# Graph-attention layer, first edge sum: one of two row splits moved from the split stage into the edge sum

## The chip, the cores and the metric

The kernel runs on one core of a Trainium2 chip. The metric is the device time of one execution in microseconds (us). Three runs of the kernel before gave 2064.51, 2064.57 and 2068.5 us; the median is 2064.57 us.

## The reference, cut to what matters

Four rounds of a graph layer and an expert layer work on x with 3327 nodes (padded to 26 tiles of 128) and 128 features. Only the first graph layer is touched by the change:

```python
def _L0_gnn_ref(node_features, adjacency_matrix, W_w, W_b, a_w, a_b):   # H = 8 heads, HD = 16
    h = node_features @ W_w.T + W_b
    h_heads = h.reshape(n, H, HD)
    s_src = jnp.einsum('nhd,d->hn', h_heads, w_src)
    s_dst = jnp.einsum('nhd,d->hn', h_heads, w_dst)
    scores = s_src[:, :, None] + s_dst[:, None, :] + a_b[0]
    scores = jax.nn.leaky_relu(scores, negative_slope=0.2)
    scores = jnp.where(adjacency_matrix[None, :, :] == 0, -1000000000.0, scores)
    attn = jax.nn.softmax(scores, axis=-1)
    h_agg = jnp.einsum('hij,jhd->ihd', attn, h_heads)
    return jax.nn.elu(h_agg.reshape(n, OUT_C) + node_features)
...
x = x + _L0_gnn_ref(_layernorm(x, axis=-1), adj, ...)
```

exp of a leaky ReLU is exp(d) on one side of zero and exp(0.2 d) on the other. So the kernel needs, for each node and head, the row of 16 features and a 1 multiplied by exp(d) (set 0, slope 1.0) and the same multiplied by exp(0.2 d) (set 1, slope 0.2). To multiply them by 0/1 edges in bf16 without loss, each f32 row is split into three bf16 parts that add up to it.

## The kernel before, in words

The program is a row of stages with a barrier of all engines between two of them. Each engine runs its own list of instructions in order; semaphores order the engines among each other. The stages at the start are:

- **Setup** loads weights and x.
- **The norm stage p0** (`norm_project_stage`) normalizes x into K.XN (called `normed` in the trace), transposes it into K.XT (`normed_t`) and projects it into HP, which lies in the buffer A0 (`g_a`). SyncE (SP) issues three adjacency tiles at the start (L317), waits for them, then waits for the row of scores (L321) and stores it (L322).
- **The split stage x0** (`split_stage`) finds the largest score, makes the exponentials on ScalarE (ACT, L493), and then for each of the two sets, in halves of 13 tiles: VectorE (DVE) multiplies HP by the exponential into a full-size f32 buffer V that lies in K.XT (L478, L479); ACT rounds V to bf16 part 0 (L504); DVE subtracts it (L487); ACT rounds the rest to part 1; DVE subtracts again and writes part 2. The parts of both sets lie in XALL (`g_xall`), 6 x 17 columns for each tile and head. Meanwhile SP loads three more adjacency tiles (L443), stores K.XN away (L447), and loads a seventh tile over K.XN when that store is done (L449).
- **The edge sum a0** (`edge_sum_stage`) goes over 26 adjacency tiles. For each, DVE turns int32 edges into bytes in K.EDGE (`make_edges`, L585), ACT copies them into one of two buffers (L559, `a_edges`), TensorE (PE) multiplies them in 26 matmuls with the set-1 half of XALL only (L573) into one of two PSUM banks, and DVE adds the three parts up (L880) into NAT, which lies in K.XT. DVE makes edges two tiles ahead. SP loads one tile after the other into landing places (L544): places 0 to 5 lie in rows of K.EDGE that are not made yet, place 6 in K.XN, place 7 in A0 over HP. A place is loaded again when its tile has become edges; EDGE_PLACES gives the place of each tile. Behind the first of these loads SP stores the whole of XALL to DRAM (L547, `head_parts`).
- **The head loop** reads both sets back from that DRAM copy, one head at a time. So set 0 is read in no other place than the head loop.

All tiles of one adjacency load are 128 x 3328 int32 (1664 KB); XALL is 5304 KB. The order of the work is written out by hand; nothing plans it.

## Time and profile before

| | before |
|---|---|
| median of 3 runs | 2064.57 us |
| the profiled execution, own time | 2063.99 us |
| its span in the trace | 2062.2 us |
| PE busy | 1675.9 us (81%) |
| DVE busy | 1353.9 us (66%) |
| ACT busy | 963.8 us (47%) |
| POOL busy | 414.5 us (20%) |
| mean granted TensorE clock | 0.908 |
| split stage x0 | about 49.5 to 78 us of the span |
| edge sum a0 | about 78 to 206.5 us of the span |

The profiled execution's own time is 1.8 us more than its span. Shares are means over stages with different limits; what the change is worth has to be read in the two stages that it touches, which take about 157 us of the 2062. A granted clock of 1.00 is 2.4 GHz and 0.50 is 1.2 GHz. In the trace "x_ex", "g_c", "x_dm" and "x_pm" are small buffers of the split stage, and a row such as "[0.67 <-PEq L438]" says how long the engine sat idle before the row and what ended that.

### The profile page before, as it was taken

How to read it: one execution, taken by the hardware profiler on the slowest of the kernel's cores; microseconds unless marked ns; L12 is line 12 of the kernel's file. 1: busy time of each engine (PE TensorE's matmuls, PEld its weight loads, DVE VectorE, ACT ScalarE, POOL GpSimd, SP SyncE). 2: the span in 40 equal slices, each digit the busy share in tenths (PEclk: the TensorE clock that was granted, in tenths of full speed). 3: DMA queues.
4: the chain of work that ended last, by engine and by line, in shares of the span. 5: the costliest groups of instructions: out<-in, count | busy, mean ns of one | idle time of the engine just before them, and what ended most of it. 6: DMA issues, size and time to landing. Idle time of an engine off the chain costs nothing. (4 is left out here: it accounts for less than half of the span.)

```text
span 2062.2 us, 32389 instructions
## 1 busy us (share of the span) xinstructions
PE 1675.9 (81%) x10527; PEld 1316.7 (64%) x10528; DVE 1353.9 (66%) x3358; ACT 963.8 (47%) x1124; POOL 414.5 (20%) x439
## 2 busy tenths in 40 slices
PE   4499788888983798669999967993798897799676
PEld 2255455555552686569999966882455676799665
DVE  4754899999998435565666664456424546678747
ACT  1433899999992253433333323331432343665322
POOL 1000000000000347112333345662001001002335
PEclk9699999999996599879999988997897898899888
DMA  4886422222271126740000005652000000400142
GB/s 155 349 319 226 90 60 60 60 60 60 60 129 41 50 70 170 211 130 1 11 10 10 15 17 166 194 179 66 0 0 23 0 0 0 113 12 32 50 112 69
DMA packets 156147, 174.28 MB, mean 85 GB/s; under 512 B 71864, under 2 KB 135426, under 8 KB 151960
## 3 DMA queue, kind: packets, MB, share of 16 engines
q1 hardware_dynamic: 141679, 136.91, 23.1%
q0 software_dynamic: 13808, 33.86, 5.1%
q10 hardware_dynamic: 576, 2.52, 0.3%
q8 instruction: 38, 0.62, 0.1%
q14 instruction: 46, 0.37, 0.1%
HBM read 125.00 MB, written 50.91 MB: 85 GB/s over the span
## 5 line engine op out<-in xcount | busy, mean ns | idle before, releaser
L718 ACT ACTIVATE head_loop_step<-head_loop_scores,head_loop_bigd 128x1664 fp8e4<-128x1664 f32 x232 | 371.0, 1671 | 18.4 <-DVE head_loop_masked L741 16.7
L783 PE MATMUL psum<-head_loop_masked,head_loop_parts 128*102 128x512 fp8e4 (+1 forms) x1664 | 329.4, 350 | 52.4 <-DVE head_loop_masked L741 50.9
L783 PEld LDWEIGHTS psum<-head_loop_masked,head_loop_parts 128*102 128x102 bf16 x1664 | 185.1, 130 | 192.7 <-issue 97.8
L741 DVE TENSOR_TENSOR head_loop_masked<-head_loop_step,edge 128x416 uint32<-128x416 uint32 x416 | 224.7, 584 | 2.2 <-ACT head_loop_step L718 1.9
L760 DVE TENSOR_SCALAR head_loop_step<-head_loop_scores,head_loop_negd 128x1664 uint8<-128x1664 f32 x184 | 198.7, 1080 | 4.4 <-DMA head_loop_scores<-head_scores 4.4
L1192 ACT ACTIVATE cosine_probs<-psum 128x512 f32<-128x512 f32 x169 | 101.0, 598 | 207.8 <-PE psum L1353 206.6
L1376 PEld LDWEIGHTS psum<-g_x,cosine_masked 128*128 128x128 f32 x1352 | 174.2, 191 | 11.6 <-DVE cosine_masked L1226 3.8
L1376 PE MATMUL psum<-g_x,cosine_masked 128*128 128x129 f32 x1352 | 180.3, 276 | 0.2
L1353 PE MATMUL psum<-normed_t,g_qt 128*128 (+1 forms) x684 | 177.3, 383 | 3.8 <-DVEq L1219 3.8
L1226 DVE SCALAR_TENSOR_TENSOR cosine_masked<-edge,cosine_probs 128x512 f32<-128x512 f32 (+1 forms) x169 | 121.5, 719 | 80.0 <-ACT cosine_probs L1192 41.3
L1778 PE MATMUL psum<-g_hp,weighted_weights 128*128 128x129 f32 x1352 | 159.0, 278 | 5.8 <-DVE weighted_weights L1718 5.6
L1778 PEld LDWEIGHTS psum<-g_hp,weighted_weights 128*128 128x128 f32 x1352 | 155.4, 194 | 7.7 <-DVE weighted_weights L1718 7.4
L559 ACT ACTIVATE a_edges<-edge 128x1664 uint16 x52 | 82.6, 1590 | 152.2 <-PE psum L573 144.6
L573 PE MATMUL psum<-g_xall,a_edges 128*128 128x408 bf16 x676 | 124.3, 345 | 30.0 <-ACT a_edges L559 30.0
L333 POOL TENSOR_TENSOR f0p_moments<-f0p_moments,neg_half 128x8 f32<-128x8 f32 (+2 forms) x4 | 5.8, 1446 | 635.0 <-DVE f0p_moments L280 635.0
L1353 PEld LDWEIGHTS psum<-normed_t,g_qt 128*128 128x128 f32 x684 | 117.8, 192 | 13.4 <-DVEq L1219 4.0
L1718 DVE SCALAR_TENSOR_TENSOR weighted_weights<-weighted_scaled,weighted_v,edge 128x1024 f32<-128x1024 f32 (+2 forms) x104 | 108.1, 1081 | 27.1 <-PE psum L1778 14.2
L573 PE MATMUL psum<-g_xs,a_edges 128*128 128x387 bf16 x676 | 114.3, 331 | 14.2 <-ACT a_edges L559 14.2
L1602 ACT ACTIVATE weighted_scaled<-g_scores,weighted_u 128x1024 f32<-128x1024 f32 (+2 forms) x104 | 98.9, 984 | 54.5 <-DVE weighted_weights L1718 54.0
L573 PEld LDWEIGHTS psum<-g_xall,a_edges 128*128 128x128 fp8e4 x676 | 64.7, 96 | 89.3 <-issue 32.0
L573 PEld LDWEIGHTS psum<-g_xs,a_edges 128*128 128x128 fp8e4 x676 | 66.6, 99 | 61.5 <-issue 16.0
L2508 ACT ACTIVATE f1m_hidden<-psum,f1m_w 128x256 f32<-128x256 f32 x132 | 56.3, 474 | 85.1 <-PE psum L2470 85.1
(438 smaller groups left out, 2798.9 us busy)
## 6 DMA issues: line engine op xcount, KB each, us to landing
edge<-in_adj SPq DMA_DIRECT2D x14, 1664.0 KB, 9.6
expert_slots<-zero SPq DMA_DIRECT2D x1, 14784.0 KB, 54.2
head_loop_scores<-head_scores SPq DMA_DIRECT2D x16, 832.0 KB, 4.6
head_loop_parts<-head_parts SPq DMA_DIRECT2D x16, 663.0 KB, 7.5
normed<-in_adj SPq DMA_DIRECT2D x6, 1664.0 KB, 8.5
g_a<-in_adj SPq DMA_DIRECT2D x6, 1664.0 KB, 8.6
f0m_w<-in_f_w SPq DMA_DIRECT2D x25, 257.0 KB, 3.0
head_parts<-g_xall SPq DMA_DIRECT2D x1, 5304.0 KB
```

The lines of the kernel that those rows point to most:

```text
L573: last = nc.tensor.matmul(K.PS[:, q, 0:n], ED[:, q, j, :].bitcast(FP8), moving(j), start=(j == 0), stop=(j == T - 1))
L718: nc.scalar.activation(ST[:, step % RING, :].bitcast(FP8), SB[:, q, :], ACT.Sigmoid, bias=BD[:, j, h:h + 1], scale=BIG, saturate=False).th ...
L741: nc.vector.tensor_tensor(ME[:, slot, :].rearrange("p (t i) -> p t i", i=P).bitcast(U32), ST[:, step % RING, :].rearrange("p (t i) -> p t ...
L760: nc.vector.tensor_scalar(ST[:, step % RING, :], SB[:, q, :], ND[:, j, h:h + 1], float(ONE8), ALU.is_ge, ALU.mult).then_inc(dve, 1)
L783: last = nc.tensor.matmul(K.PS[0:C, 4 * q + b, 0:n], XH[:, q, j, :], ME[:, masked_slot(q, j), at:at + n].bitcast(FP8), start=(j == 0), sto ...
L1192: nc.scalar.activation(PB[:, g % RING, :], K.PS[:, g % RING, :], ACT.Exp).then_inc(expd, 1)
L1226: nc.vector.scalar_tensor_tensor(PA[:, g % RING, :].rearrange("p (a n) -> p a n", a=2), K.EDGE[:, bass.ds(2 * c, 2), 2 * g:2 * g + 2, :].r ...
L1353: last = nc.tensor.matmul(K.PS[:, g % RING, :].rearrange("p (a b i) -> p b a i", a=2, b=2)[:, b], QT[:, (2 * g + b) * P:(2 * g + b + 1) * ...
L1376: last = nc.tensor.matmul(K.PS[:, 5 + a, 0:P + 1], PA[:, g % RING, (2 * a + b) * P:(2 * a + b + 1) * P], X1[:, 2 * g + b, :], start=(g == ...
L1602: nc.scalar.activation(TS[:, k % TRING, 0:n], SB[:, cols(g)], ACT.Copy, scale=U[:, j:j + 1])\
L1718: nc.vector.scalar_tensor_tensor(W[:, k % RING, 0:m * P].rearrange("p (t i) -> p t i", i=P), TS[:, k % TRING, 0:m * P].rearrange("p (t i) ...
L1778: last = nc.tensor.matmul(K.PS[:, 3 * (g % 2) + i // 3, (i % 3) * C:(i % 3 + 1) * C], W[:, k % RING, i * P:(i + 1) * P], HP[:, j, 0:C], st ...
```

## The change

Set 0 leaves the split stage. The split stage makes both exponentials still (set 0's into a buffer EX0 that lives longer, `g_ex`), but multiplies and splits set 1 only. Set 0 is split inside the edge sum by the new class LateSplit, half by half, over a new f32 buffer of 13 tiles (`a_late`): DVE does one of six pieces in each of the first six tiles, between making the edges of the tile two ahead and the total of the tile; ACT does four roundings behind its edge copies of tiles 1, 2, 4 and 5.

The loads move with it: five adjacency tiles are loaded in the norm stage, one in the split stage, none over K.XN there. Place 6 (K.XN) is filled at the start of the edge sum; place 7 (over HP) is first used by tile 10, when the second half of HP has been multiplied; XALL is stored behind the load of tile 11, when all six pieces are done. ACT's loop of the edge sum is written out in place of a hardware loop.

```diff
@@ split_stage
-                    sp.dma_start(*then_load).then_inc(loaded, 16)
-                    sp.wait_ge(loaded, 16 * len(first_loads) + 16)
+                    sp.wait_ge(loaded, 16 * len(first_loads))
...
+                if late is not None:
+                    nc.scalar.activation(late[0], DM[:].rearrange("p h t -> p t h"), ACT.Exp, scale=late[1])
...
+class LateSplit:
+    def open(self, sb, sem):
+        self.V = sb("late", [P, HALF, HEADS, HC], F32)
+    def vector(self, v, n):
+        nc, V = self.nc, self.V
+        half, step = divmod(n, 3)
+        ts = self.halves[half]
+        if step == 0:
+            if half:
+                v.wait_ge(self.v_ready, 3)
+            nc.vector.tensor_copy(V[:, :, :, HD], self.EX[:, ts])
+            nc.vector.tensor_tensor(V[:, :, :, 0:HD], self.H4[:, ts],
+                                    bcast_last(self.EX[:, ts]...), ALU.mult).then_inc(self.v_ready, 1)
+        else:
+            v.wait_ge(self.part_ready, 2 * half + step)
+            left = (V[:], self.XS(2)[:, ts])[step - 1]
+            nc.vector.tensor_tensor(left, V[:], self.XS(step - 1)[:, ts], ALU.subtract).then_inc(self.v_ready, 1)
+    def scalar(self, act, n):
+        half, part = divmod(n, 2)
+        act.wait_ge(self.v_ready, 3 * half + part + 1)
+        self.nc.scalar.activation(self.XS(part)[:, self.halves[half]], self.V[:], ACT.Copy).then_inc(self.part_ready, 1)
...
-EDGE_PLACES = (0, 1, 2, 3, 4, 5, 6, 7, 3, 4, 5, 6, 7, 3, 4, 5, 6, 7, 5, 6, 7, 5, 6, 7, 6, 7)
+EDGE_PLACES = (0, 1, 2, 3, 4, 5, 6, 3, 4, 5, 7, 6, 3, 4, 5, 7, 6, 4, 5, 7, 6, 5, 7, 6, 7, 6)
...
@@ edge_sum_stage, sync
+                        elif EDGE_PLACES[it] == 7:
+                            sp.wait_ge(late.v_ready, 4)
...
-                        if it == ahead:
+                        if it == 11:
+                            sp.wait_ge(late.v_ready, 6)
                             sp.dma_start(*store).then_inc(stored, 16)
@@ edge_sum_stage, scalar
+                    for it in range(T):
+                        act.wait_ge(edges_made, it + 3)
+                        act.wait_ge(summed, it + 1)
+                        nc.scalar.activation(ED[:, it % 2]..., K.EDGE[:, it]..., ACT.Copy).then_inc(staged, 1)
+                        if it in (1, 2, 4, 5):
+                            late.scalar(act, (1, 2, 4, 5).index(it))
@@ edge_sum_stage, vector
                         if it + 2 < T:
                             take_tile(it + 2)
+                        if it < 6:
+                            late.vector(v, it)
                         total(it, it % 2)
@@ layer0_gnn
-                               loads=[(landing[it], adj_tile(it)) for it in range(3)])
+                               loads=[(landing[it], adj_tile(it)) for it in range(5)])
...
-            split_stage(nc, K, "x0", HP, HEADS, HD, P + HEADS, (1.0, SLOPE), (parts(0), parts(1)), V,
-                        first_loads=[(landing[it], adj_tile(it)) for it in range(3, 6)],
-                        store=(D["xn0"], K.XN[:]), then_load=(landing[6], adj_tile(6)))
+            split_stage(nc, K, "x0", HP, HEADS, HD, P + HEADS, (SLOPE,), (parts(1),), V,
+                        first_loads=[(landing[5], adj_tile(5))], store=(D["xn0"], K.XN[:]), late=(EX0[:], 1.0))
+            late = LateSplit(nc, HP[:, :, 0:P]..., EX0[:], parts(0))
...
-                           adj=D["adj"], landing=landing, ahead=7, store=(D["xd"], XALL[:]))
+                           adj=D["adj"], landing=landing, ahead=6, late=late, store=(D["xd"], XALL[:]))
```

DVE at the end of the split stage and the start of the edge sum, before (the two UNCONDITIONAL_BRANCH rows are the stage boundary):

```order
L487 TENSOR_TENSOR g_xall<-normed_t,g_xall 128x104x17 x2
L478 COPY normed_t<-x_ex 128x104
L479 TENSOR_TENSOR normed_t<-g_a,x_ex 128x104x16
L478 COPY normed_t<-x_ex 128x104
L479 TENSOR_TENSOR normed_t<-g_a,x_ex 128x104x16
L487 TENSOR_TENSOR normed_t<-normed_t,g_xall 128x1768 x2
L487 TENSOR_TENSOR g_xall<-normed_t,g_xall 128x104x17 x2
L438 UNCONDITIONAL_BRANCH
L577 UNCONDITIONAL_BRANCH
L585 TENSOR_SCALAR edge<-edge 128x3328 x3
L880 TENSOR_REDUCE normed_t<-psum 128x136
```

The same place on DVE in the changed kernel (L633 makes edges, L931 is the total, L526, L527 and L533 are pieces of the late split):

```order
L486 TENSOR_TENSOR g_xall<-normed_t,g_xall 128x104x17 x2
L438 UNCONDITIONAL_BRANCH
L625 UNCONDITIONAL_BRANCH
L633 TENSOR_SCALAR edge<-edge 128x3328 x3
L526 COPY a_late<-g_ex 128x104
L527 TENSOR_TENSOR a_late<-g_a,g_ex 128x104x16
L931 TENSOR_REDUCE normed_t<-psum 128x136
L633 TENSOR_SCALAR edge<-edge 128x3328
L533 TENSOR_TENSOR a_late<-a_late,g_xall 128x1768
L931 TENSOR_REDUCE normed_t<-psum 128x136
L633 TENSOR_SCALAR edge<-edge 128x3328
L533 TENSOR_TENSOR g_xall<-a_late,g_xall 128x104x17
```

Eight DVE instructions of the second set are gone from ahead of the boundary, and eight of the same shapes stand behind it, one piece in each of six tiles.

ACT in the edge sum of the changed kernel (L598 is the edge copy, L538 a rounding of the late split; before, the edge copy L559 stood alone in a loop):

```order
L505 ACTIVATE g_xall<-normed_t 128x104x17 x4
L438 UNCONDITIONAL_BRANCH
L591 UNCONDITIONAL_BRANCH
L598 ACTIVATE a_edges<-edge 128x1664 x2
L538 ACTIVATE g_xall<-a_late 128x104x17
L598 ACTIVATE a_edges<-edge 128x1664
L538 ACTIVATE g_xall<-a_late 128x104x17
L598 ACTIVATE a_edges<-edge 128x1664 x2
L538 ACTIVATE g_xall<-a_late 128x104x17
```

Four roundings have moved behind edge copies 1, 2, 4 and 5, each ahead of the next edge copy.

SP before, from the loads of the split stage on:

```order
L443 DMA edge<-in_adj 128x3328 x3
L447 DMA normed<-normed 128x3328
L449 DMA normed<-in_adj 128x3328
L438 UNCONDITIONAL_BRANCH
L536 UNCONDITIONAL_BRANCH
L544 DMA g_a<-in_adj 128x3328
L547 DMA head_parts<-g_xall 128x21216
L544 DMA edge<-in_adj 128x3328 x3
L544 DMA normed<-in_adj 128x3328
```

SP in the changed kernel:

```order
L443 DMA edge<-in_adj 128x3328
L447 DMA normed<-normed 128x3328
L438 UNCONDITIONAL_BRANCH
L572 UNCONDITIONAL_BRANCH
L583 DMA normed<-in_adj 128x3328
L583 DMA edge<-in_adj 128x3328 x3
L583 DMA g_a<-in_adj 128x3328
L583 DMA normed<-in_adj 128x3328
L588 DMA head_parts<-g_xall 128x21216
L583 DMA edge<-in_adj 128x3328 x3
```

The store of XALL has moved behind six loads (tiles 6 to 11), and the stage begins with six tiles landed in place of seven.

## Rows read from the trace of the kernel before

**Rows 1.** Windows by stage: length, busy PE, PEld, DVE, ACT, POOL, granted clock, DMA, GB/s.

```profile
15.00:49.50 34.50, 19.68 (x92) 11.23 (x92) 20.85 (x96) 7.99 (x14) 5.74 (x4) 0.97 0.40 152
49.50:78.00 28.50, 0.96 (x3) 0.58 (x3) 26.33 (x26) 16.10 (x12) 0.00 (x0) 0.50 0.79 299
82.00:88.40 6.40, 6.40 (x28) 2.97 (x29) 1.61 (x1) 1.59 (x1) 0.00 (x0) 0.74 1.10 407
88.40:140.00 51.60, 51.60 (x286) 27.10 (x285) 26.21 (x22) 17.49 (x11) 0.00 (x0) 1.00 0.96 395
133.00:138.00 5.00, 5.00 (x29) 2.66 (x28) 2.62 (x3) 1.59 (x1) 0.00 (x0) 1.00 0.89 317
```

**Rows 2.** Timeline of DVE and ACT in the split stage: start, duration, row.

```profile
54.27 0.25 DVE L478 COPY normed_t<-x_ex 128x104 f32<-128x104 f32 x1
...
61.99 3.91 DVE L487 TENSOR_TENSOR g_xall<-normed_t,g_xall 128x1768 bf16<-128x1768 f32 x2
62.11 1.71 ACT L504 ACTIVATE g_xall<-normed_t 128x1768 bf16<-128x1768 f32 x1 [0.22 <-DVE normed_t L487]
65.81 0.25 DVE L478 COPY normed_t<-x_ex 128x104 f32<-128x104 f32 x1
65.94 1.89 DVE L479 TENSOR_TENSOR normed_t<-g_a,x_ex 128x1664 f32<-128x1664 f32 x1
...
73.53 3.92 DVE L487 TENSOR_TENSOR g_xall<-normed_t,g_xall 128x1768 bf16<-128x1768 f32 x2
...
78.11 5.50 DVE L585 TENSOR_SCALAR edge<-edge 128x3328 uint8<-128x3328 int32 x3 [0.67 <-PEq L438]
```

**Rows 3.** Lines of the edge sum, 78 to 207 us: busy, mean ns, idle before.

```profile
L573 PE MATMUL psum<-g_xall,a_edges 128*128 128x408 bf16 x676 | 124.3, 345 | 30.0 <-ACT a_edges L559 30.0
L559 ACT ACTIVATE a_edges<-edge 128x1664 uint16 x26 | 41.4, 1590 | 81.8 <-PE psum L573 76.8 <-DVE edge L585 5.0
```

**Rows 4.** Timeline of the edge sum: PE, and one tile on DVE and ACT.

```profile
81.94 124.34 PE L573 MATMUL psum<-g_xall,a_edges 128*128 128x408 bf16 x676 [30.01 <-ACT a_edges L559]
...
88.40 0.58 DVE L880 TENSOR_REDUCE normed_t<-psum 128x136 f32<-128x408 f32 x1 [4.80 <-PE psum L573]
88.90 1.88 DVE L585 TENSOR_SCALAR edge<-edge 128x3328 uint8<-128x3328 int32 x1
93.12 0.58 DVE L880 TENSOR_REDUCE normed_t<-psum 128x136 f32<-128x408 f32 x1 [2.33 <-PE psum L573]
93.20 1.59 ACT L559 ACTIVATE a_edges<-edge 128x1664 uint16 x1 [3.13 <-PE psum L573]
```

**Rows 5.** Timeline of SP's DMA issues, split stage and start of the edge sum.

```profile
49.75 1.30 SPq L443 DMA_DIRECT2D edge<-in_adj  x3
51.09 0.90 SPq L447 DMA_DIRECT2D normed<-normed  x1
70.17 0.33 SPq L449 DMA_DIRECT2D normed<-in_adj  x1
...
78.16 0.42 SPq L547 DMA_DIRECT2D head_parts<-g_xall  x1
```

**Rows 6.** SP's waits, 10 to 330 us: total, times, longest.

```profile
SPq L321 <- ACT g_xall L385: 28.7, 1, 28.7
...
SPq L438 <- DMA normed<-in_adj: 6.7, 1, 6.7
```

**Rows 7.** Line L443, the loads of the split stage: issue and landing.

```profile
L443 SPq DMA_DIRECT2D edge<-in_adj x3: 356/421/431, 49.8 to 50.6; - x3
...
DMA to landing us min/median/max: 7.0/10.6/15.5
```

**Rows 8.** Line L317, the loads of the norm stage.

```profile
L317 SPq DMA_DIRECT2D edge<-in_adj x3: 392/421/432, 15.9 to 16.8; - x3
...
DMA to landing us min/median/max: 6.9/10.6/14.1
```

**Rows 9.** Line L544, the loads of the edge sum.

```profile
DMA to landing us min/median/max: 6.5/8.7/12.0
```

More of the change, by code:

```diff
@@ L418, in split_stage @@
 def split_stage(nc, K, name, HP, heads, hd, score_col, sets, XS, V, coef=None, keep=None, first_loads=(),
-                store=None, then_load=None):
+                store=None, late=None):
     ctx, sb, sem = open_stage(nc, name)
@@ L504, in _, with __init__ @@
                             nc.scalar.activation(XS[k](part)[:, ts], V[:, ts], ACT.Copy).then_inc(part_ready, 1)
-EDGE_PLACES = (0, 1, 2, 3, 4, 5, 6, 7, 3, 4, 5, 6, 7, 3, 4, 5, 6, 7, 5, 6, 7, 5, 6, 7, 6, 7)
+class LateSplit:
+    def __init__(self, nc, H4, EX, XS):
+        self.nc, self.H4, self.EX, self.XS = nc, H4, EX, XS
+        self.halves = (slice(0, HALF), slice(HALF, T))
+    def open(self, sb, sem):
+        self.V = sb("late", [P, HALF, HEADS, HC], F32)
+        self.v_ready, self.part_ready = sem("late_v_ready"), sem("late_part_ready")
+    def vector(self, v, n):
[7 more added lines that the diff above has]
+            nc.vector.tensor_tensor(V[:, :, :, 0:HD], self.H4[:, ts],
+                                    bcast_last(self.EX[:, ts].rearrange("p t h -> p (t h)"), HD)
+                                    .rearrange("p (t h) c -> p t h c", t=HALF), ALU.mult).then_inc(self.v_ready, 1)
+        else:
[7 more added lines that the diff above has]
+EDGE_PLACES = (0, 1, 2, 3, 4, 5, 6, 3, 4, 5, 7, 6, 3, 4, 5, 7, 6, 4, 5, 7, 6, 5, 7, 6, 7, 6)
 def edge_sum_stage(nc, K, name, moving, n, finish, links, bufs=None, adj=None, landing=None, ahead=None,
-                   store=None):
+                   late=None, store=None):
     ctx, sb, sem = open_stage(nc, name)
@@ L531, in edge_sum_stage @@
         TMP = bufs(sb) if bufs else None
+        if late is not None:
+            late.open(sb, sem)
         staged, summed, sum_free, dve = sem("staged"), sem("summed"), sem("sum_free"), sem("dve")
@@ L551, in _ @@
             def _(act):
+                if adj is not None:
+                    for it in range(T):
+                        act.wait_ge(edges_made, it + 3)
+                        act.wait_ge(summed, it + 1)
+                        nc.scalar.activation(
+                            ED[:, it % 2].rearrange("p b i -> p (b i)").bitcast(U16),
+                            K.EDGE[:, it].rearrange("p b i -> p (b i)").bitcast(U16), ACT.Copy).then_inc(staged, 1)
+                        if it in (1, 2, 4, 5):
+                            late.scalar(act, (1, 2, 4, 5).index(it))
+                    return
                 with act.Fori(0, T // 2) as t:
                     for q in range(2):
-                        if adj is not None:
-                            act.wait_ge(edges_made, 2 * t + q + 3)
                         act.wait_ge(summed, 2 * t + q + 1)
@@ L871, in natural @@
                 return c[:, 1:17, :].rearrange("p (a h) t -> p a t h", a=2)
-            split_stage(nc, K, "x0", HP, HEADS, HD, P + HEADS, (1.0, SLOPE), (parts(0), parts(1)), V,
-                        coef=(natural(C1), natural(C2)), keep=D0,
-                        first_loads=[(landing[it], adj_tile(it)) for it in range(3, 6)],
-                        store=(D["xn0"], K.XN[:]), then_load=(landing[6], adj_tile(6)))
+            EX0 = inner.enter_context(nc.sbuf_tensor("g0_ex0", [P, T, HEADS], F32))
+            split_stage(nc, K, "x0", HP, HEADS, HD, P + HEADS, (SLOPE,), (parts(1),), V,
+                        coef=(natural(C1), natural(C2)), keep=D0, first_loads=[(landing[5], adj_tile(5))],
+                        store=(D["xn0"], K.XN[:]), late=(EX0[:], 1.0))
+            late = LateSplit(nc, HP[:, :, 0:P].rearrange("p t (h c) -> p t h c", c=HD), EX0[:], parts(0))
             def sum_parts(v, link, it, ps, base, done, tmp):
```

## The prediction

> **What bounds the kernel now.** I read the windows by stage first, then the timeline of the split stage, then the lines and one tile of the edge sum, then SP's issues, waits and landings. In the windows [rows 1] the reader is to see two stages with different owners: from 49.5 to 78 us DVE is busy 26.33 of 28.50 us while PE does 0.96, and from 88.4 to 140 us PE is busy all of 51.60 us while DVE does 26.21 and ACT 17.49. The split stage is bound by DVE; the edge sum by PE, without a gap: the only idle time in front of its 676 matmuls is the 30.0 us before the first [rows 3, 4]. One tile of the edge sum takes 4.72 us (two totals start at 88.40 and 93.12). In that period DVE sits idle 2.33 us and ACT 3.13 us, both waiting for PE [rows 4]. So DVE work that leaves the first stage shortens it one for one, and the same work in the second is free as long as it fits into those gaps and PE's inputs stay on time.
>
> **The split stage, removed.** Set 0's DVE work runs from 54.27 us (its copy) to the start of the next set's copy at 65.81 us; the last set runs from there to 73.53 + 3.92 = 77.45 us, and the next stage begins 0.67 us later, at 78.11 [rows 2]. With one set the list ends where set 0 ends now, at 61.99 + 3.91 = 65.90 us. Gain: 65.81 - 54.27 = 11.54 us. The order of the exponentials is turned, but each has the same size and place, so the set that stays starts when set 0 starts now.
>
> What would be late next in that stage? ACT's last rounding ends at 62.11 + 1.71 = 63.82 us [rows 2]. SP: today it waits 6.7 us for the seventh tile after the issue at 70.17 + 0.33, so until 77.2 us, nearly as late as DVE [rows 5, 6]; that load goes. What is left is one load and the store of K.XN. The three loads land at 49.8 + 7.0 = 56.8, about 60.8 and 50.6 + 15.5 = 66.1 us, the store at 70.2 [rows 5, 7]: one after the other, 4.0 to 5.3 us each. One load and the store are then through at 61 to 62 us, four before DVE. Cost 0.
>
> The norm stage gets two more loads. Its three land at 22.8, about 27 and 16.8 + 14.1 = 30.9 us, some 4 us apiece [rows 8]; five are there at about 39 us. SP's next instruction waits until 46.04 us for ACT anyhow: 28.7 us behind the three issues that end at 17.3 [rows 6]. Cost 0; the cover is 7 us.
>
> **The edge sum, added.** In the first six tiles DVE gets a piece of about 2.0 us: copy and multiply are 65.81 to 65.94 + 1.89 = 67.83, a subtraction 3.91 / 2 [rows 2]. The gap is 2.33 us, so DVE's list is full but fits, with 0.3 to 0.4 us left in each tile. Losing that costs nothing at once: a total may come a whole tile late before PE misses the bank, and edges are made two tiles ahead. ACT gets four roundings of 1.71 us into gaps of 3.13 us.
>
> The wait that is added is the ring: total of tile k 0.50 (to the next start), edges 1.88, DVE piece 2.0, ACT rounding 1.71, and behind it, in ACT's queue, the edge copy 1.59 that PE waits for: 7.7 us from the end of tile k. That copy is for tile k + 3, which PE starts two periods, 9.43 us, after that end. Some 1.7 us are left, less about 0.1 to 0.2 us for each of four hand-overs: about 1.1. Cost 0.
>
> No row shows DVE or ACT writing XALL while PE streams from it. From below nothing can be gained, as PE has no gap. From above: pieces of double length make DVE's tile 0.50 + 1.88 + 4.0 = 6.4 us, 1.7 over PE's, six times, 10 us. The nearest row is the edge making itself: 5.50 us for three with PE idle [rows 2], 1.88 us each with PE and DMA running [rows 4]; no slowing. I take 0.
>
> The first tile: in the 6.40 us from 82 us the clock is 0.74 on average, and it was 0.50 (the 1.2 GHz level) in all of the split stage before it [rows 1]. The first total starts 88.40 - 81.94 = 6.46 us after PE's first matmul and not 4.72 [rows 4]. PE sits idle for 30.0 us ahead of that matmul now [rows 3] and for some 18 us then; as the clock was already low in the mean of the whole idle stretch, I take the same slow first tile.
>
> **The loads of the edge sum.** All times move by -11.54, so tile 0 starts at 70.4 us and tile k ends at 76.8 + 4.72 k. Six tiles are there. Tile 6 is issued at 66.3 us with nothing beside it. Tiles 7, 8, 9 go out when tiles 3, 4, 5 have become edges (79, 84, 89 us), tile 10 when HP is used up (91), tile 11 at 93. One load takes 6.5 us at best [rows 9] and the stream runs at 395 GB/s [rows 1]: 1664 KB in 4.3 us, 5304 KB in 13.8 us. From 89 us on the queue is full: tiles 9, 10, 11 land at about 95, 99 and 104, the store of XALL (issued at 100, after the sixth piece) is through at 117 to 118, tile 12 lands at 122, tile 13 at 126. DVE would take tile 12 at 120 us; it is 2 us late. For PE it has to be taken by 124.7 (PE wants it at 128.6, less 1.9 for edges, 1.6 for the copy and 0.4 of hand-overs). So 3 us are left, and each later tile wins 0.4 us on PE's 4.72. Before, the store went out at 78.16 behind one load [rows 5], and the longest landing was 12.0 us [rows 9] with PE never waiting; seven tiles of cover hid it. Now five do. Cost 0, with 3 us of cover.
>
> The Trainium skill (DMA: Bandwidth & Descriptors, "Where 436 GB/s comes from") speaks against this part: it says that between HBM and SBUF the memory side limits a core to some 358 GB/s. By it a load is 4.8 us and the store 15.2 us, an estimate from that page: tile 12 would land at 125 us, 0.3 late, and the lag would grow to about 1 us by the last tile, so the sum would be 1 us higher. The row of 51.60 us at 395 GB/s is above that limit, so I go by the row.
>
> ACT's loop is written out, and POOL clears used semaphores one stage boundary earlier in the program; both I take at 0, within 1 us either way.
>
> **Sum.** -11.54 + 0 + 0 + 0. The profiled execution took 2063.99 us (span 2062.2 and 1.8 around it): 2063.99 - 11.54 = 2052.45 us, call it 2052.5. Its 2063.99 is 0.6 us below the median of the runs, 2064.57, which on that base would give 2053.0.
>
> **Rivals.**
> 1. The store starves the edge sum. If the stream falls to the lowest rate of the busy stretch, 317 GB/s [rows 1], a load takes 5.4 us and the store 17.1: tile 12 lands near 129.4, 4.7 us after its last moment, and each of the 13 later tiles loses 0.66 more, 13 us in all: 2065.7, no change. For it: six tiles of cover in place of seven and the store in mid-stage. Against it: that row has a DMA share of 0.89, so demand and not the queue set its rate. Chance 0.06.
> 2. The split stage does not end with DVE. If the store of K.XN needs its 19.1 us (51.09 to 70.17) whatever stands ahead of it, SP ends at 50.2 + 19.1 = 69.3, 3.4 us after DVE: 2055.9. Against it: the even steps of the landings [rows 7]. Chance 0.04.
> 3. PE keeps its clock over the shorter idle time. Then the first tile takes 4.72 us: 1.7 less, 2050.8. Against it: the 0.50 of the whole split stage. Chance 0.03.
> 4. Slower than before: PE itself slows while DVE and ACT write into the rows of XALL whose other half it streams. The place is tiles 0 to 5, 28.3 us of PE. At half speed that costs 28.3 us: 2080.8; it outweighs the gain from 41% on. For it: no row excludes it. Against it: PE's 345 ns mean over 676 matmuls holds while DVE, ACT and DMA all write SBUF beside it [rows 3]. Chance 0.05.
>
> **How the numbers follow.** The forecast has 0.82. A measurement tells about 0.2% (4 us) from no change. Forecast, rivals 2 and 3 are faster by more: 0.82 + 0.04 + 0.03 = 0.89. Rival 1 is within: 0.06. Rival 4 is slower: 0.05. The range for 8 in 10 is 2050 to 2059: below, the clock of rival 3 and a little; above, rival 2, the 1 us for code and semaphores, the 1 us of the lower rate and a few tiles late by some 3 us in all.
>
> **What would show it.** In the changed profile: the split stage ends 11.5 us sooner and DVE's last row ends it; the matmuls of the edge sum show no idle time but that before the first, and take some 124 us from first to last; DVE's idle time in front of totals 1 to 5 falls to under 0.5 us each; each edge copy of tiles 3 and 6 starts 1 to 1.5 us late and PE does not notice; the edge making of tile 12 waits some 2 us for its load. A PE that waits for a_edges around tiles 3 to 7 (ring) or 12 to 25 (loads), or a split stage that ends on SP, would make the forecast wrong.

## The result, and the profile after

| | before | after |
|---|---|---|
| median of the runs shown with the result | 2064.62 us (4 runs, 2064.51 to 2068.5) | 2049.33 us (4 runs, 2047.04 to 2053.12) |
| the profiled execution, own time | 2063.99 us | 2049.77 us |
| its span | 2062.2 us | 2048.0 us |

The ratio is 0.9921, with an interval of 0.9909 to 0.9933; by the medians the changed kernel is faster by 15.3 us. The prediction said 2052.5 us, 2050 to 2059. The direction was right, and the gain came out 3 us larger than the sum and 0.7 us outside the range. Between the two profiles the span fell by 14.2 us: 11.5 of them where the prediction puts them, and the rest 1500 us later in the program, at a place that it priced at nothing.

**The split stage.** DVE's timeline of the changed kernel, from the first reduction of the stage to the first edges (start, duration, row); it answers to [rows 2].

```profile
50.58 0.50 DVE L392 TENSOR_REDUCE x_pm<-g_a 128x8 f32<-128x208 f32 x1 [6.23 <-PEq L258]
...
62.77 3.92 DVE L486 TENSOR_TENSOR g_xall<-normed_t,g_xall 128x1768 bf16<-128x1768 f32 x2
67.35 5.50 DVE L633 TENSOR_SCALAR edge<-edge 128x3328 uint8<-128x3328 int32 x3 [0.67 <-PEq L438]
```

One set is left. Its last subtraction ends at 62.77 + 3.92 = 66.69 us, and the edges begin 0.66 us later, as before. From the reduction to the edges it takes 67.35 - 50.58 = 16.77 us; the forecast for it was the 11.54 us of one set's pitch less. SP's waits say that nothing else came late (SP's own queue, total, times, longest; it answers to [rows 6]):

```profile
SPq L438 <- PEq L438: 4.3, 1, 4.3
SPq L438 <- DMA normed<-normed: 4.0, 1, 4.0
```

SP waits 4.0 us for the store, and then 4.3 us for the other engines at the barrier. The prediction had "four before DVE".

**The edge sum.** PE's timeline, in answer to [rows 4]:

```profile
71.02 124.13 PE L621 MATMUL psum<-g_xall,a_edges 128*128 128x408 bf16 x676 [18.29 <-ACT a_edges L598]
```

676 matmuls in 124.13 us (124.34 before), with no idle time but the 18.29 us ahead of the first. Less the first tile (6.25 us, and 6.46 before, to the first total), it is 117.88 us in both. DVE's timeline shows a piece in a tile's gap (L526, L527 and L533 are pieces, L931 totals, L633 edges):

```profile
81.98 0.58 DVE L931 TENSOR_REDUCE normed_t<-psum 128x136 f32<-128x408 f32 x1 [0.43 <-PE psum L621]
82.48 1.88 DVE L633 TENSOR_SCALAR edge<-edge 128x3328 uint8<-128x3328 int32 x1
84.28 2.00 DVE L533 TENSOR_TENSOR g_xall<-a_late,g_xall 128x1768 bf16<-128x1768 f32 x1
86.70 0.58 DVE L931 TENSOR_REDUCE normed_t<-psum 128x136 f32<-128x408 f32 x1 [0.42 <-PE psum L621]
...
105.57 0.58 DVE L931 TENSOR_REDUCE normed_t<-psum 128x136 f32<-128x408 f32 x1 [2.33 <-PE psum L621]
```

The gap of 2.33 us ahead of a total has become 0.42, and returns when the pieces are over. On ACT the rounding pushes an edge copy back (timeline of ACT):

```profile
77.33 1.59 ACT L598 ACTIVATE a_edges<-edge 128x1664 uint16<-128x1664 uint16 x1 [0.71 <-PE psum L621]
81.59 1.71 ACT L538 ACTIVATE g_xall<-a_late 128x1768 bf16<-128x1768 f32 x1 [2.67 <-DVE a_late L533]
83.21 1.57 ACT L598 ACTIVATE a_edges<-edge 128x1664 uint16<-128x1664 uint16 x1
86.76 1.59 ACT L598 ACTIVATE a_edges<-edge 128x1664 uint16<-128x1664 uint16 x1 [1.99 <-PE psum L621]
```

Tile 3's copy would start one period after 77.33, at 82.05; it starts at 83.21, 1.16 late, and the next is on time again. Tiles 5 and 6 have copies as late as that (1.27 and 1.17 us). PE never notices.

The loads (waits, 50 to 200 us: total, times, longest):

```profile
DVE edge L633 <- DMA edge<-in_adj: 4.1, 3, 2.1
...
DVE edge L633 <- DMA normed<-in_adj: 0.9, 1, 0.9
```

Four edge makings wait for a load, the longest 2.1 us. That one is tile 12's, made at 122.39 us; tile 13's is made at 126.38. The store of XALL, issued at 100.45 us, takes 17.9 us to land. From 77.4 to 129 us the core moves 373 GB/s:

```profile
71.02:77.27 6.25, 6.25 (x28) 2.97 (x29) 3.76 (x5) 3.40 (x2) 0.00 (x0) 0.77 0.28 117
77.40:129.00 51.60, 51.60 (x287) 27.05 (x285) 35.83 (x28) 22.28 (x14) 0.00 (x0) 1.00 0.92 373
```

(Windows, columns as in [rows 1].) The Trainium skill's limit of some 358 GB/s (DMA: Bandwidth & Descriptors, "Where 436 GB/s comes from") does not hold in this row either. In the norm stage, which has two loads more, SP still ends its wait on ACT's row of scores, 28.1 us long (28.7 before). The first window is tile 0: 6.25 us where 6.46 was before, at a mean clock of 0.77. PE's clock did not survive the shorter idle time.

**Where the other 3 us are.** Four PE instructions, each the first of its stage, serve as marks (timeline of PE before, and then after):

```profile
1612.59 3.78 PE L1960 MATMUL psum<-normed_t,f_w 128*128 128x256 f32 x8 [4.22 <-DVEq L2002]
...
1736.40 1.11 PE L345 MATMUL psum<-ident,normed 128*128 128x128 f32 x4 [7.91 <-DVE normed L287]
...
1769.80 1.04 PE L1775 MATMUL psum<-zero 128*128 128x387 bf16 x3 [6.98 <-DVE weighted_weights L1718]
...
1969.95 1.13 PE L2683 MATMUL psum<-ident,f3m_rows 104*128 104x104 f32 x5 [13.80 <-DMA f3m_rows<-capacity_slots]
```

```profile
1602.46 3.78 PE L2011 MATMUL psum<-normed_t,f_w 128*128 128x256 f32 x8 [5.42 <-DVEq L2053]
...
1724.49 1.12 PE L345 MATMUL psum<-ident,normed 128*128 128x128 f32 x4 [6.75 <-DVE normed L287]
...
1756.74 1.04 PE L1826 MATMUL psum<-zero 128*128 128x387 bf16 x3 [6.98 <-DVE weighted_weights L1769]
...
1955.95 1.13 PE L2734 MATMUL psum<-ident,f3m_rows 104*128 104x104 f32 x5 [13.66 <-DMA f3m_rows<-capacity_slots]
```

The marks are f2m (an expert layer), p3 (a norm stage), the weighted sum and f3m (the last expert layer). The lead of the changed kernel is 10.13, 11.91, 13.06 and 14.00 us at them, though no line of these stages differs: 1.78 us are won from f2m to p3 (1.16 of them less idle time ahead of p3, 6.75 against 7.91), 1.15 in p3, 0.94 in the weighted sum. Ahead of f2m it is the reverse, 1.20 us of idle time more (5.42 against 4.22).

What differs is the clear of used semaphores. A stage that opens when fewer than 42 semaphores are free has POOL clear the used ones, behind a barrier of all engines of its own. LateSplit takes two semaphores. Line L116 before, and then after (count, duration in ns as min, median and max, first and last start in us; three instructions before, at two places):

```profile
L116 POOLq EVENT_SEMAPHORE_RANGE_CLEAR  x3: 92/654/655, 871.9 to 1729.6; - x3
```

```profile
L116 POOLq EVENT_SEMAPHORE_RANGE_CLEAR  x2: 657/667/677, 834.9 to 1599.7; - x2
```

Before, the two clears stand ahead of cos_prep (872 us) and of p3 (1730); after, ahead of p1 (835) and of f2m (1600). p3 begins with DVE alone, and PE cold behind it. Its windows before, and then after:

```profile
1730.00:1735.00 5.00, 0.00 (x0) 0.00 (x0) 4.15 (x26) 0.00 (x0) 1.01 (x1) 0.55 0.01 2
1735.00:1740.00 5.00, 2.91 (x11) 2.51 (x12) 4.83 (x26) 0.60 (x1) 2.63 (x2) 0.50 0.00 0
1740.00:1745.00 5.00, 5.00 (x22) 3.58 (x21) 4.86 (x24) 1.88 (x3) 2.04 (x2) 0.58 0.02 3
1770.00:1775.00 5.00, 5.00 (x24) 4.73 (x23) 3.94 (x4) 4.58 (x5) 0.00 (x0) 0.51 0.76 173
```

```profile
1718.90:1723.90 5.00, 0.00 (x0) 0.00 (x0) 4.70 (x29) 0.00 (x0) 1.41 (x2) 0.87 0.00 0
1723.90:1728.90 5.00, 3.72 (x12) 2.52 (x12) 4.86 (x26) 0.60 (x1) 3.04 (x2) 0.50 0.00 0
1728.90:1733.90 5.00, 4.61 (x29) 3.29 (x28) 4.86 (x24) 1.66 (x3) 1.43 (x2) 0.95 0.01 3
1758.90:1763.90 5.00, 5.00 (x41) 5.00 (x41) 3.92 (x4) 3.77 (x4) 0.00 (x0) 0.88 0.77 175
```

The rows are taken at about the same distance from p3's first matmul, and the last of each at the start of the weighted sum. They give how long PE works at 0.50 in each stage. Before, a mean of 0.58 over the 5 us from 1740 means that the clock rises near 1744.2 us, 7.8 us behind p3's first matmul; after, 0.95 over the 5 us from 1728.90 puts the rise near 1729.4, 4.9 us behind it. In the weighted sum it is 5.1 and 3.4 us in the same way. f2m begins cold as well; its first 5 us, before and then after:

```profile
1612.59:1617.59 5.00, 5.00 (x14) 4.20 (x15) 1.94 (x4) 1.90 (x4) 0.00 (x0) 0.50 0.01 2
1602.46:1607.46 5.00, 5.00 (x17) 4.23 (x18) 1.94 (x4) 2.01 (x5) 0.00 (x0) 0.60 0.01 2
```

The next 5 us have 0.97 and 1.00, so PE works 5.3 us at 0.50 before and 4.0 after. With the idle time ahead (4.22 and 5.42) the clock rises 9.5 and 9.4 us behind the end of PE's work before f2m, at the same point: the barrier has PE start 1.2 us later into a slow stretch that ends when it would have ended anyhow, and half of the 1.2 us comes back in f2m. So the 1.2 us of the barrier itself are won at one place and lost at the other; what is left, 1.78 + 1.15 + 0.94 - 1.20 = 2.7 us, goes with less work at 0.50 in three cold starts. That the clears' places make the 3 us was the theory to test, against two others: that the runs' spread makes them, or that the new loads and the late store do.

### The profile page after: what moved, and what is told of

Its sections match the earlier page's. It is cut to its first block and busy times, and to the rows that moved or that the text cites. A ratio compares the mean times of both kernels' runs of the same rounds, so it can differ in the third digit from the quotient of the medians.

```text
span 2048.0 us, 32309 instructions
## 1 busy us (share of the span) xinstructions
PE 1671.5 (82%) x10527; PEld 1313.9 (64%) x10528; DVE 1354.0 (66%) x3358; ACT 962.9 (47%) x1124; POOL 415.0 (20%) x439
## 3 DMA queue, kind: packets, MB, share of 16 engines
HBM read 125.00 MB, written 50.91 MB: 86 GB/s over the span
## 5 line engine op out<-in xcount | busy, mean ns | idle before, releaser
L621 PE MATMUL psum<-g_xall,a_edges 128*128 128x408 bf16 x676 | 124.1, 345 | 18.3 <-ACT a_edges L598 18.3
L621 PE MATMUL psum<-g_xs,a_edges 128*128 128x387 bf16 x676 | 114.2, 331 | 14.2 <-ACT a_edges L607 14.2
L2041 ACT ACTIVATE f_relu<-psum,f_b 128x256 f32<-128x256 f32 x104 | 49.3, 474 | 67.7 <-PE psum L2011 67.7
## 6 DMA issues: line engine op xcount, KB each, us to landing
head_parts<-g_xall SPq DMA_DIRECT2D x1, 5304.0 KB, 17.9
```

The lines of the kernel that those rows point to most:

```text
L621: last = nc.tensor.matmul(K.PS[:, q, 0:n], ED[:, q, j, :].bitcast(FP8), moving(j), start=(j == 0), stop=(j == T - 1))
```

## The experiments

Each was timed beside the kernel before; its median was 2066.88 us beside e1 to e4, 2066.40 beside e5 to e8 and 2066.85 beside e9 to e11 (2062.3 to 2069.24 in 41 runs). So ratios are compared, and medians within one group.

**e1: the kernel before with two semaphores that nobody uses.**

```diff
+        if adj is not None:
+            sem("spare0"), sem("spare1")
```

> The kernel before, with two unused semaphores more in the edge sum, so that the two clears of used semaphores fall at the stage boundaries where the changed kernel has them (ahead of p1 and f2m and not of cos_prep and p3). Theory A (about 3 of the 15 us come from the place of the clears: no barrier ahead of p3, where PE then keeps or regains its clock sooner): 2061 to 2062.5 us. Theory B (the clears are neutral, the 3 us are the luck of the clock from run to run, or come from the new code): 2064 to 2065 us, as before.

Measured: 2063.82 us (11 runs), ratio 0.9985 (0.9976 to 0.9995): 3.1 us faster than before by two allocations. In absolute terms that is just under theory B's range; but the base here is 2066.88 us, 2.3 above the one that the ranges were written from, and the difference is theory A's. The clears moved to 848 and 1615 us. From f2m's mark to p3's it takes 122.20 us, from there to the weighted sum 32.34 and on to f3m 199.45, as in the changed kernel (122.03, 32.25, 199.21) and not as before (123.81, 33.40, 200.15). The profiled execution as a whole took 2065.94 us, 2 us more than before's, because other stages were slower in it. So moving the clears changes these stages with no other edit in the program; e4 below limits what follows from that.

**e2: the changed kernel with two semaphores fewer,** so that the clears stand where they stood before.

```diff
-        adj_in = [sem(f"adj_in{p}") for p in range(max(EDGE_PLACES) + 1)] if adj is not None else None
+        adj_in = {p: sem(f"adj_in{p}") for p in range(2, max(EDGE_PLACES) + 1)} if adj is not None else None
```

> The changed kernel with two semaphores fewer (those of landing places 0 and 1, which nothing uses in the edge sum), so that the clears fall where they fell before the change. Theory A: 2052 to 2053.5 us, the 11.5 us of the split stage alone. Theory B: 2049 to 2050 us, as the changed kernel.

Measured: 2053.81 us (5 runs), ratio 0.9935 (0.9921 to 0.9949). PE's marks at f2m, p3 and the weighted sum, 1602.00, 1725.84 and 1759.24 us, lie 123.84 and 33.40 us apart, as before (123.81 and 33.40) and not as after (122.03 and 32.25). The stages follow the clears in the trace; the median shows the change with the clears left alone at -13.1 us, between the two theories, and the ratio cannot be told from that of e5, timed in another group (0.9934).

**e3: the changed kernel without the late split,** set 0's rows filled with ones by POOL in the split stage.

```diff
+                    nc.gpsimd.memset(blank, 1.0).then_inc(blanked, 1)
...
-                        if it in (1, 2, 4, 5):
-                            late.scalar(act, (1, 2, 4, 5).index(it))
...
-                        if it < 6:
-                            late.vector(v, it)
```

> The changed kernel without the late split: set 0 is not computed, its rows are filled with ones by POOL in the split stage, and the two loads and the store that wait for the late split wait for edges of the same age. Clears as in the changed kernel. If the six DVE pieces and four ACT roundings are free under PE: 2049 to 2050 us, the same as the changed kernel, PE from first to last matmul of the edge sum 124.1 us. If they cost PE time or its clock: below 2048 us.

Measured: 2059.47 us (5 runs), ratio 0.9965 (0.9952 to 0.9979): slower than the kernel that does the work. The experiment was spoiled by its filler. POOL's timeline and then DVE's in the split stage of e3:

```profile
49.88 9.18 POOL L460 MEMSET g_xall<- 128x10608 bf16 x1 [19.95 <-POOLq L258]
```

```profile
50.89 0.28 DVE L394 TENSOR_REDUCE x_g<-psum 8x1 f32<-8x128 f32 x1 [0.47 <-PE psum L403]
51.21 7.87 DVE L395 TENSOR_SCALAR x_dg<-ident,x_g 8x8 f32<-8x8 f32 x1
```

An 8x8 operation of DVE, 0.22 us in the changed kernel, lasts 7.87 us, until POOL's fill is over (49.88 + 9.18 = 59.06; 51.21 + 7.87 = 59.08). Its time says nothing about the late split. Its edge sum does: the 676 matmuls take 125.27 us without a gap, and 117.88 behind the first tile, no less than with the late split. e10 repeats the question without POOL.

**e4: the kernel before with the new loads, places and late store only** (and two spare semaphores, so that its clears stand as in e1). Both sets are still split in the split stage.

```diff
-EDGE_PLACES = (0, 1, 2, 3, 4, 5, 6, 7, 3, 4, 5, 6, 7, 3, 4, 5, 6, 7, 5, 6, 7, 5, 6, 7, 6, 7)
+EDGE_PLACES = (0, 1, 2, 3, 4, 5, 6, 3, 4, 5, 7, 6, 3, 4, 5, 7, 6, 4, 5, 7, 6, 5, 7, 6, 7, 6)
...
-                               loads=[(landing[it], adj_tile(it)) for it in range(3)])
+                               loads=[(landing[it], adj_tile(it)) for it in range(5)])
```

> The kernel before with the new loads alone: five adjacency tiles in the norm stage, one in the split stage, the new landing places, the store of XALL behind tile 11; both sets are split in the split stage as before; two unused semaphores, so that the clears fall as in the changed kernel. If the loads are neutral: the same as the kernel with the two semaphores alone, within 0.7 us (theory A 2061 to 2062.5, theory B 2064 to 2065). If the later store or the loads in the norm stage cost: 1 us or more above it, with PE waiting for edges between tiles 12 and 25 or a longer norm stage.

Measured: 2066.41 us (11 runs), ratio 0.9998 (0.9989 to 1.0007). So the loads bring nothing, and the theory that they made the 3 us falls. In the edge sum of its trace they cost nothing either: 676 matmuls in 124.50 us without a gap, and the norm stage is no longer than e1's. But e1 is the kernel to compare it with, as its clears stand at the same places, and it lies 2.6 us above e1: the moved clears and the loads together win nothing that can be told. The profile shows where. Each of f2m's steps (DVE's adds of results to `nodes`, thirteen of them) takes some 8.81 us in place of 8.69 in e1 and after, so that f2m's mark to p3's is 123.39 us, 1.4 more than after, though f2m's slow start is as short as there (3.9 us). Then PE works 6.8 us at 0.50 in p3 and 4.7 in the weighted sum, nearer to before's 7.8 and 5.1 than to after's 4.9 and 3.4. So the clears' places are not all that sets the clock there. Why f2m's steps are longer in e4 is not known.

**e5: the changed kernel again; e6 and e7: its clears put at chosen stages.**

```diff
-    if len(nc.free_semaphores) < STAGE_SEMS:
+    if name in ("p1", "p3"):
```

(e6; e7 has "cos_prep" and "f2m" in that place.)

> The changed kernel itself, beside the next three on one chip, as their base (clears ahead of p1 and f2m). Theory A (the place of the second clear, off p3, is worth about 3 us): 14 to 16 us below the kernel before. Theory B (the place is neutral, the first measurement was the luck of the clock): 11 to 13 us below it, like the changed kernel with the old places, which was 13.1 below.

> The changed kernel with the clears ahead of p1 and p3: the first where the change has it, the second where it was before. Theory A: 2 to 3 us above the changed kernel, since PE idles 8 us and not 7 ahead of p3 and works longer at the low clock there. Theory A2 (the first clear matters, not the second): the same as the changed kernel. Theory B: the same as all others within 1 us.

> The changed kernel with the clears ahead of cos_prep and f2m: the first where it was before, the second where the change has it. Theory A: the same as the changed kernel within 1 us. Theory A2: 2 to 3 us above it. Theory B: the same as all others within 1 us.

Measured: e5 2051.64 us (5 runs, ratio 0.9934, 0.9922 to 0.9947; 14.8 us below the kernel before by the medians, as theory A had it, and 13.6 by the ratio, between A and B), e6 2056.65 (6 runs, 0.9952, 0.9939 to 0.9965), e7 2052.16 (6 runs, 0.9932, 0.9916 to 0.9949). A clear ahead of cos_prep in place of p1 costs nothing that can be told; one ahead of p3 in place of f2m costs 5.0 us by the medians, and 3.7 by the ratios (0.0018), whose intervals overlap a little. The trace of e6, PE at the marks:

```profile
1606.60 3.78 PE L2011 MATMUL psum<-normed_t,f_w 128*128 128x256 f32 x8 [4.23 <-DVEq L2053]
...
1730.60 1.11 PE L345 MATMUL psum<-ident,normed 128*128 128x128 f32 x4 [7.99 <-DVE normed L287]
1735.57 1.91 PE L345 MATMUL psum<-ident,normed 128*128 128x128 f32 x8
...
1764.02 1.04 PE L1826 MATMUL psum<-zero 128*128 128x387 bf16 x3 [6.99 <-DVE weighted_weights L1769]
```

And that of e5, with the same code but for the one line:

```profile
1601.48 3.78 PE L2011 MATMUL psum<-normed_t,f_w 128*128 128x256 f32 x8 [5.43 <-DVEq L2053]
...
1723.52 1.12 PE L345 MATMUL psum<-ident,normed 128*128 128x128 f32 x4 [6.74 <-DVE normed L287]
1728.46 1.04 PE L345 MATMUL psum<-ident,normed 128*128 128x128 f32 x8
...
1755.78 1.04 PE L1826 MATMUL psum<-zero 128*128 128x387 bf16 x3 [6.98 <-DVE weighted_weights L1769]
```

From f2m to p3 it is 124.00 us in e6 and 122.04 in e5, in p3 33.42 and 32.26; eight transposes take 1.91 us at the low clock and 1.04 at the full one. Ahead of f2m the clear costs its 1.2 us (5.43 against 4.23). The old pattern and the new one can be switched by this line alone. These marks account for 2.7 us; the two profiled executions lie 9.3 us apart, the rest of it in stages that the line does not touch.

All profiles together: from the end of PE's work ahead of f2m to f3m's mark it takes 361.6 to 361.7 us in the three kernels with a clear ahead of p3 (before, e2, e6), and 358.6 to 359.5 in nine of the ten with one ahead of f2m; the tenth, e4, lies with the three. The times say the same with more noise: the ratios of the changed kernel average 0.9944 with the clear ahead of p3 (e2, e6) and 0.9929 with it ahead of f2m (the first result, e5, e7), some 3 us apart, an estimate, as single intervals overlap.

**e8: the changed kernel with 11 matmuls into an unused bank at the start of the edge sum,** while DVE makes the first edges.

```diff
+                    for j in range(WARM):
+                        nc.tensor.matmul(K.PS[0:3 * HC, 6, 0:n], warm, moving(j), start=True, stop=True)
```

> The changed kernel with eleven matmuls more at the start of the edge sum, into a PSUM bank that nothing reads, in the 4 us in which PE waits for the first edges. If the clock rises with PE's work and not with the tiles: the first tile takes 4.7 to 5 us in place of 6.4, the granted clock is 1.00 from tile 0 on, and the time is 1.3 to 1.7 us below the changed kernel. If the extra matmuls delay the first tile or the clock does not rise: the same or up to 0.5 us above it.

Measured: 2048.06 us (6 runs), ratio 0.9915 (0.9901 to 0.9929), the lowest of all, 3.6 us under e5 by the medians; the intervals overlap. Its PE timeline and windows:

```profile
65.27 3.91 PE L617 MATMUL psum<-g_xall 128*51 128x408 bf16 x11 [14.34 <-PEq L438]
69.21 123.43 PE L625 MATMUL psum<-g_xall,a_edges 128*128 128x408 bf16 x676
```

```profile
69.00:70.00 1.00, 0.97 (x4) 0.43 (x4) 1.00 (x2) 0.79 (x2) 0.00 (x0) 0.50 1.00 426
70.00:71.00 1.00, 1.00 (x6) 0.45 (x4) 1.00 (x2) 0.87 (x1) 0.00 (x0) 0.70 0.78 333
71.00:72.00 1.00, 1.00 (x7) 0.51 (x6) 1.00 (x3) 0.00 (x0) 0.00 (x0) 1.00 0.16 67
```

PE starts 3.94 us ahead of the first edge matmul, and the clock rises some 5.3 us behind that start, in the first tile still. The first tile takes 5.55 us (clock 0.87) in place of 6.25, and not the 4.7 to 5 that were expected. In e9, which has the same warm matmuls, it takes 5.32; in the eleven profiles without them 6.2 to 7.5. So rival 3 named a loss that is there; filling the idle time gets a part of it back, 0.7 us against the profile of after and 1.7 against that of e5. The 3.6 us of the medians are more than the first tile gives.

**e9: e8 with eight more warm matmuls in p3,** while PE is idle there (the edit beyond e8's).

```diff
+                if name == "p3":
+                    for _ in range(8):
+                        nc.tensor.matmul(K.PS[:, 3, 0:512], K.IDENT[:], K.XT[:, 0:512], start=True, stop=True)
```

> The changed kernel with eleven extra matmuls at the start of the edge sum, as before, and eight more at the start of the norm stage p3, where PE idles 6.8 us. If the clock there is worth something as the runs with the moved clear suggest: PE keeps 1.00 into p3 and the time from the start of p3 to the first weighted edge is under 36 us in place of 36.7; 0.5 to 1.5 us below the kernel with the eleven matmuls alone (16 to 19.5 us below the kernel before). If p3 is bound by DVE and ACT: the same as that kernel.

Measured: 2051.17 us (5 runs), ratio 0.9917 (0.9904 to 0.9931), the same as e8. The clock is 1.00 for as long as PE works in p3, but from DVE's first copy of p3 to the first matmul of the weighted sum it takes 37.71 us in place of after's 38.07, 0.36 less: where no clear stands ahead of it, p3 has little more to win from PE's clock. In this profile the last stage is 2.4 us longer than in the others; that is not explained.

**e10: the changed kernel without DVE's pieces.** V is filled once with ones and ACT rounds it six times; set 0 isn't split. The two waits of SP for pieces are replaced by waits for edges and roundings.

```diff
+        if n == 0:
+            self.nc.vector.memset(self.V[:], 1.0).then_inc(self.v_ready, 1)
...
-                        if it in (1, 2, 4, 5):
-                            late.scalar(act, (1, 2, 4, 5).index(it))
+                        if 1 <= it <= 6:
+                            late.scalar(act, it - 1)
```

> The changed kernel without the six DVE pieces: set 0 is not computed, DVE fills the buffer with ones once, and ACT makes six roundings out of it behind the edge copies of tiles 1 to 6; loads and clears as in the changed kernel. If the late pieces are free: 14 to 16 us below the kernel before, as the changed kernel, and PE takes 124 to 125.5 us from first to last matmul of the edge sum, as in all runs so far. If they cost: at least 1 us less than that.

Measured: 2054.24 us (5 runs), ratio 0.9932 (0.9919 to 0.9946), that of the changed kernel; the 676 matmuls take 125.00 us, inside the 124.1 to 125.1 of the two profiles of the changed kernel, and behind the first tile 117.88 us once more. Taking DVE's pieces away gains nothing.

**e11: the changed kernel with the edges of tiles 3 to 8 made twice,** 1.88 us more of DVE in each of six tiles.

```diff
+                        if 3 <= it <= 8:
+                            link(nc.vector.tensor_scalar(K.EDGE[:, it:it + 1, :, :]..., landing[EDGE_PLACES[it]]...,
+                                                         float(ONE8), None, ALU.mult))
```

> The changed kernel with the edges of tiles 3 to 8 made twice, one after the other: 1.9 to 2.1 us more on DVE in each of six tiles, where it sits idle 0.4 us now. If the cover of the ring is what the prediction said (about 1.1 us, then PE waits): DVE runs behind by 1.5 to 1.7 us more in each of tiles 1 to 5, 8 us in all, the ring takes about 10 us in place of 7.7, PE waits for edge copies from tile 3 or 4 on, 4 to 8 us in all, and the time is that much above the changed kernel. If the two buffers of each step hide more: PE waits under 2 us and the time is within 2 us of it.

Measured: 2054.31 us (5 runs), ratio 0.9944 (0.9931 to 0.9958). Its PE timeline:

```profile
70.98 15.63 PE L621 MATMUL psum<-g_xall,a_edges 128*128 128x408 bf16 x78 [18.29 <-ACT a_edges L598]
86.79 9.60 PE L621 MATMUL psum<-g_xall,a_edges 128*128 128x408 bf16 x52 [0.18 <-ACT a_edges L598]
99.15 4.88 PE L621 MATMUL psum<-g_xall,a_edges 128*128 128x408 bf16 x26 [2.76 <-ACT a_edges L598]
105.19 94.50 PE L621 MATMUL psum<-g_xall,a_edges 128*128 128x408 bf16 x520 [1.17 <-ACT a_edges L598]
```

Now PE waits for edges: 0.18 + 2.76 + 1.17 = 4.1 us, the first time at tile 3, as expected of a thin cover (4 to 8 us). The ratio is 0.0010 above e5's, 2 us, with overlapping intervals, so the wait is read from the trace and not from the times. The cover is real and thin: the pieces fit, and about twice as much work does not.

## Why the prediction was right, and where it failed

- **The split stage, -11.54:** right. 28.31 us before from reduction to edges (the reduction's start at 49.80 us to 78.11 of [rows 2]), 16.77 after. DVE's last row ends it; rival 2 (SP ends the stage) did not happen.
- **The pieces in the edge sum, 0:** right, and tested from both sides: without them (e3, e10) nothing is gained, PE taking 117.88 us behind the first tile with and without; with more than that (e11) PE waits. The gap ahead of the totals fell to 0.42 us ("under 0.5"), edge copies came 1.2 us late; that tile 5's would too was missed. Rival 4 (PE slows) did not happen.
- **The loads, 0:** right. The longest wait of an edge making is tile 12's, 2.1 us ("2 us late"), its load and the next landing at 122.4 and 126.4 us (122 and 126 forecast); the store took 17.9 us, and PE saw none of it. e4 has the loads without the late split, and PE sees none of them there either; that its median is 2.6 us above e1's goes, by its profile, with f2m and p3. Rival 1 did not happen.
- **The slow first tile:** right; 6.25 us, the clock at 0.50 until about 74 us.
- **The step that failed:** "POOL clears used semaphores one stage boundary earlier in the program; both I take at 0, within 1 us either way". That the clears move was known from the list of instructions; what stands behind each of the places was not read in the trace. The mechanism of the change was right; this term was mis-sized. By the profiles the move is worth 2.7 us net; by times 3.1 (e1) and 5.0 (e6 against e5), while e2 against e5 and e4 against before show none that can be told. The barrier's own 1.2 us cancels, won ahead of p3 and lost ahead of f2m. What a price of 0 left out is that the stages behind the clears start with PE cold, and that PE does more or less of its work at 0.50 with what stands ahead of it: that won 0.6 us in f2m, 1.15 in p3 and 0.94 in the weighted sum. With this term the sum is 2063.99 - 11.54 - 2.7 = 2049.75, and the profile gave 2049.77. That the agreement is so close is luck: all other stages happened to cancel between these two profiles, while the head loop alone, which no run changes, takes from 384.8 to 387.6 us in the thirteen (from its first sums on PE to the first row of the merge on DVE).
- **The range** was too narrow below for another reason as well: it went from one profiled execution, with 1 us for what is unknown, while the same kernel before spreads over 7 us in 41 runs and the changed one over 6.4 in nine (2047.04 to 2053.47). The median of the nine, 2050.16, is inside the range: that the first four fell 0.7 us outside it is within the spread, the 2.7 us are not. A part of that spread can be seen: the first tile of the edge sum took 6.25 us in one profile of the changed kernel and 7.25 in the other (mean clock 0.65), since the clock rose 2.9 us after PE's start in the one and 5.1 in the other.

What stays open: why f2m's steps are longer in e4, and why PE works for a shorter time at 0.50 in p3 and the weighted sum when the second clear stands ahead of f2m. In f2m the question is answered: the clock rises 9.3 to 9.8 us behind the end of PE's earlier work in all thirteen profiles, wherever the clear stands. In p3 and the weighted sum it is 7.8 and 5.1 us at 0.50 with a clear ahead of p3 (before, e2, e6) and 4.9 to 5.1 and 3.0 to 3.4 without (after, e1, e3, e5, e7, e8, e10). But in e4, whose way from f2m to p3 is 1.4 us longer than after's, it is 6.8 and 4.7, and in e11, where it is 1.2 us shorter, 6.2 and 4.3. So the gain goes with when p3 starts, which a clear moves and other things move too; that this is the cause is not shown.

## What to carry to other kernels

Work of an engine that bounds one stage is free in another stage whose bound is elsewhere, if it fits into that engine's gaps there and if the chain through the next engine's queue is counted up to the tile that waits for it. Whatever a change allocates can move side effects far from it, such as a clear with its barrier: find each in the engines' lists, then price the place where it lands and the place that it leaves in the trace. In a stage that PE enters cold, look at the granted clock of its first microseconds with and without the change: here 2.7 us of a gain of 14 lay in three such starts. Such a gain is not safe: e4 moved the same clears and kept none of it.

## What was not expected of the hardware

- A POOL fill of 128 x 10608 bf16 (9.18 us) held an 8x8 operation of DVE for 7.87 us (e3). The Trainium skill (SBUF — State Buffer, "SBUF: two separate sides") says that DVE and GpSimd share a port pair, and that the one that starts first holds it for its whole instruction, for some kinds of DVE operations only. The ends of the two rows, 0.02 us apart, agree with that; that the port is the cause is not shown, as no run here has the operation beside another fill.
- The clock rose 2.9 and 5.1 us behind the start of PE's edge sum in two executions of the same kernel, and 5.3 us behind the start of e8's warm matmuls: the moment moved the length of the first tile by 1.0 us from run to run.
